# One predicated copy for each level of a six-level pick, over four row tiles where it had two copies over two tiles each

### What does this kernel compute?

```python
x = x + tanh(g_xattn) * attention(layernorm(x), ctx, mask)
xf = layernorm(layernorm(x)) * gamma + beta
tile_idx = argmax(where(in_best_cluster, sign(xf) @ tile_sigs.T, -inf))
x_slice = take_along_axis(xf, DIMS[tile_idx], axis=1)   # 16 features of a token
u = (x_slice - tile_min) / (tile_max - tile_min)
out = zeros.at[:, DIMS[tile_idx]].set(spline(u, tile_idx) * output_scale)
x = x + tanh(g_ffn) * out
```

### Which lines change?

Each of the six levels is one copy over all four row tiles instead of two copies over two tiles each, so the tree has 6 copies where it had 12, and the marks of the chain in this stage fall from 21 to 15. A level waits for the whole level before it, where a half waited for the same half. The last three small statistics stood ahead of the first level's two copies and of the second level's first one; they stand now ahead of the first, the second and the third level.

```diff
-            chain = Chain(dve, v_chain, {0: 11, 1: 3, 2: 5, 3: 21}, NB, made[0], v_apart)
+            chain = Chain(dve, v_chain, {0: 11, 1: 3, 2: 5, 3: 15}, NB, made[0], v_apart)
...
                     rows = normed_rows(st, 3)
-                    ready = [chain.local, chain.local]
+                    ready = chain.local
                     for n in range(6):

                         width = HALF >> n
-                        for h, half in enumerate((slice(0, R // 2), slice(R // 2, R))):
-                            if 2 * n + h < 3:
-                                x1_between(3 + 2 * n + h)
-                            chain.wait(apart=True, value=ready[h])
-                            chain.mark(nc.vector.copy_predicated(
-                                rows[:, half, D - width:D],
-                                KBITS[:, half, n:n + 1].to_broadcast([P, R // 2, width]),
-                                rows[:, half, D - 2 * width:D - width]))
-                            ready[h] = chain.local
+                        if n < 3:
+                            x1_between(3 + n)
+                        chain.wait(apart=True, value=ready)
+                        chain.mark(nc.vector.copy_predicated(
+                            rows[:, :, D - width:D],
+                            KBITS[:, :, n:n + 1].to_broadcast([P, R, width]),
+                            rows[:, :, D - 2 * width:D - width]))
+                        ready = chain.local
                     chain.wait()
                     nc.vector.tensor_copy(XS[:, :, :], rows[:, :, D - DS:D]).then_inc(gathered, 1)
```

### What does the profiler show before the change?

The page is one execution under the profiler, slowest core; times in us unless marked ns, Lnnn a source line. Parts: engine busy times, 40 slices in busy tenths (PEclk is TensorE's granted clock), DMA queues, the critical chain, the costliest instruction groups (busy, mean ns, idle before and its releaser), DMA issues.

```text
span 668.0 us, 10872 instructions
## 1 busy us (share of the span) xinstructions
PE 529.4 (79%) x2920; PEld 330.3 (49%) x2920; DVE 515.0 (77%) x1291; ACT 368.6 (55%) x693; POOL 411.1 (62%) x469
## 2 busy tenths in 40 slices
PE   2997989897988889897979898898747619998830
PEld 1664757565564647464746566574525407211100
DVE  4259798988988898969898798979895864578750
ACT  1666779585766668576958486766726400112110
POOL 2308466766766686856676666858586621357774
PEclk9999899899998999899999698979957655555555
DMA  8503346253434344251624343330302300000000
GB/s 303 185 1 157 127 158 260 109 200 128 158 128 158 126 157 184 113 216 66 253 110 191 126 157 127 158 127 0 127 18 110 126 1 2 3 5 6 7 7 4
DMA packets 19763, 76.81 MB, mean 115 GB/s; under 512 B 6256, under 2 KB 7424, under 8 KB 17664
## 3 DMA queue, kind: packets, MB, share of 16 engines
q1 hardware_dynamic: 17376, 75.73, 29.0%
q0 software_dynamic: 2048, 0.53, 0.4%
q10 hardware_dynamic: 288, 0.00, 0.0%
HBM read 42.17 MB, written 34.08 MB: 114 GB/s over the span
## 4 chain that ended last, share of the span: by engine, by line
PE 39%; DVE 23%; issue 22%; POOL 7%; ACT 6%; DVEq 1%; DMA 1%; ACTq 0%; POOLq 0%
PE PS L899 8%; PE PS L959 5%; PE PS L1054 4%; PE PS L1055 4%; POOL out_dram L633 4%; DVE WV L1277 4%; PE PS L961 4%; PE PS L960 3%; DVE XH L1330 3%; ACT JUNK L734 3%; PE PS L887 2%; PE PS L876 2%; DVE X L1251 2%; PE PS L917 2%; DVE ST L1345 2%
## 5 line engine op out<-in xcount | busy, mean ns | idle before, releaser
L670 ACT ACTIVATE SG<-PS,GB 128x512 f16<-128x512 f32 x128 | 99.0, 777 | 73.1 <-PE PS L899 72.3
L887 PE MATMUL PS<-XT,CT 128*128 128x512 f32 x256 | 132.7, 611 | 1.3 <-ACT XT L670 0.5
L1251 DVE SCALAR_TENSOR_TENSOR X<-PS,COEF,X 128x512 f32<-128x512 f32 x128 | 93.0, 740 | 38.8 <-PE PS L961 38.7
L899 PE MATMUL PS<-IDENT,XH 128*128 128x128 f32 x480 | 82.8, 302 | 25.4 <-POOL XH L593 22.3
L633 POOL DMA_INDIRECT out_dram<-X,IDX x64 | 64.4, 1006 | 52.0 <-DVE X L1499 34.6
L959 PE MATMUL PS<-CTXH,PTH 128*128 128x512 f32 x128 | 67.7, 529 | 32.6 <-DVE PTL L1233 24.2
L1330 DVE COPY_PREDICATED XH<-KBITS,XH 128x1024 f32<-128x1024 int32 (+3 forms) x180 | 88.0, 543 | 0.6
L899 PEld LDWEIGHTS PS<-IDENT,XH 128*128 128x128 f32 x480 | 64.6, 155 | 47.8 <-POOL XH L593 20.3
L1345 DVE BATCH_NORM_STATS2 ST<-X 128x6 f32<-128x512 f32 x128 | 81.7, 682 | 4.2 <-DMA X<-in_x_dram 4.2
L670 ACT ACTIVATE XT<-PS 128x512 f32<-128x512 f32 x128 | 74.2, 600 | 17.7 <-PE PS L876 17.6
L616 POOL TENSOR_SCALAR X<-X,YA,YC 128x1024 f32<-128x1024 f32 x64 | 79.3, 1254 | 5.4 <-POOL YC L607 5.4
(11 more groups left out here) (171 smaller groups left out, 1042.9 us busy)
## 6 DMA issues: line engine op xcount, KB each, us to landing
X<-in_x_dram SPq DMA_DIRECT2D x16, 2048.0 KB, 8.5
out_dram<-X SPq DMA_DIRECT2D x64, 512.0 KB, 2.8
CTX<-in_ctx_dram SPq DMA_DIRECT2D x16, 512.0 KB, 3.8
out_dram<-X,IDX POOLq DMA_INDIRECT x64, 2.1
SLOPE<-L_ffn_spline_slopes_dram SPq DMA_DIRECT2D x1, 64.0 KB, 4.7
XN<-_L_ffn_spline_bases_dram SPq DMA_DIRECT2D x1, 64.0 KB, 2.2
XN<-L_ffn_spline_slopes_dram SPq DMA_DIRECT2D x1, 64.0 KB, 2.2
G<-in_g_xattn_dram ACTq DMA_DIRECT2D x1, 0.5 KB, 2.9
```

The source lines that it names most:

```text
L670: nc.scalar.activation(out, source, function, **more).then_inc(bank_free, 1)
L887: mm = nc.tensor.matmul(SC, CT[:, c, :], XT[:, c % 4, :], start=(c == 0), stop=(c == NC - 1))
L899: last = nc.tensor.transpose(dst[:, i * P:(i + 1) * P], normed_rows(st, 2)[:, i, c * P:(c + 1) * P], IDENT[:, :])
L1251: nc.vector.scalar_tensor_tensor(X1[:, k, i, cols], OB[n % 2], COEF[:, i:i + 1], X[:, k, i, cols], ALU.mult, ALU.add, accum_out=OSUM[:, i, ...
```

### How long did it take before?

| | us |
|---|---|
| time before, median of 3 runs (lowest to highest) | 667.28 (666.7 to 670.49) |
| the profiled execution's own time | 669.8 |
| span of the profiled execution | 668.0 |
| VectorE busy in the span | 515.0 (77%) |
| TensorE matmul busy | 529.4 (79%) |
| GpSimd busy | 411.1 (62%) |
| ScalarE busy | 368.6 (55%) |
| the tree's 180 copies on XH, busy (the 12 copies of the last batch are a group of their own) | 88.0 |

### What happened to the run time?

Change in run time: +5.6%.

The kernel took 708.97 us (median of 6 runs, 704.15 to 710.05) against 670.89 us (666.70 to 674.36) for the kernel before beside it: 1.056 of its time, 95% interval 1.050 to 1.062, or 38 us more. The forecast was 675 us, 667 to 682.

A forecast was written before the change was run, and what follows sets the result against it. The prediction took the loop over batches to be bound by a ring of waits between TensorE and VectorE. Of 0.4 to 1.2 us delay a batch it counted 0.5 us, 8 us over 16 batches, so 675 us, range 667 to 682.

The forecast's parts named there:

- What is gained and lost in the tree: VectorE's six-level copy tree: fewer copies, but halves no longer hide each other's latency; it ends some 0.4 us later.
- 3.1 us: Estimated time of the same elements in five copies, at 1.05 ns an element and 0.2 us a copy.
- five hand-overs of 0.17 us: Waits between the tree's whole-level copies, each now bare, costing up to 0.17 us; with the five copies about 3.7 us.
- The order: Last small statistic, awaited by GpSimd's reciprocal root, stands behind 3072 copied elements a partition instead of 2048: 1.2 us later.
- What the ring of waits feels: Loop where TensorE's readout products and VectorE wait for each other: 0.5 us a batch felt, 8 us in 16 batches.
- The strongest other way: Hand-overs hide behind copies' fixed time and CTXL doesn't yield to the longer copy: 0.4 us fewer a batch, 661 us.
- The direction: Whole kernel: slower at 0.65, same at 0.22, faster at 0.13.

### Why was the prediction wrong?

The main cause of the slowdown: the last small statistic, which GpSimd's power function waits for, stands behind 1024 more copied elements a partition, so the power function starts 1.2 us later (9.26 us instead of 8.07 us behind the key maximum, VectorE's reduction of the keys). TensorE, which transposes the rows normalised by it, starts on them 1.28 us later and stands idle for 2.76 us instead of 1.78 us; its granted clock falls from full (2.4 GHz) to half (1.2 GHz) in nearly every step, and stays there for some 10 us. Of the 38 us lost, the longer chain by itself is 15 us and the clock some 22 us. With TensorE kept busy in this wait by useless transposes, the kernel after took 673.8 us and the kernel before 658.5 us: filling the wait gave back 35 us after the change and 13 us before it.

Point by point:

- *What is gained and lost in the tree.* The prediction took the tree to end some 0.4 us later, because each level now waits bare for the level before it. In the profiles it ended 11.39 us behind the key maximum after and 11.09 us before, 0.30 us later; the five later levels took 3.67 us, where 3.7 us was forecast. So the step was right, though not each of its terms: 3.1 us and five hand-overs of 0.17 us are 3.95 us, and only three of the five are bare. With these five levels as whole copies and the order left as it was, the kernel took 668.1 us against 671.8 us for the kernel before, no loss; with the wait filled in both, 6.0 us more.
- *The order.* It took the last statistic, and with it the power function, to come 1.2 us later. Measured: the power function started 1.19 us later. It also had it right that GpSimd's subtraction CTXL gives way to the longer copy, so that the wait hides nothing: CTXL took 4.40 us beside a 2.47 us copy, 3.24 us beside a 1.31 us copy, 2.35 us at the shortest. With the two statistics moved to the change's places and all twelve copies kept, the kernel took 692.8 us against 671.8 us.
- *What the ring of waits feels* (the part of these delays that comes back in every batch) was the step that failed, twice. First, 0.5 us a batch was chosen between 0.4 and 1.2 us, without an argument; at full clock it was 15.2 us in 16 batches, 0.95 us each, and 1.25 us in a regular step of the loop. There, the step grew by what the transposes of the normalised rows were later by (1.24 us): the later statistic was felt whole. Second, the sum held no term for TensorE's clock, which took some 22 us. The rows for it were in the profile of before: a slice of the page's clock line at 6 to 8 tenths here and there in the loop, and two neighbouring steps of 30.07 us and 32.85 us, the first at a granted clock of 1.00, the second at 0.84. From the second to the twelfth step of the loop, all eleven steps of the kernel after are 2.5 to 3.3 us longer than the same steps with the wait filled; of the kernel before three are, by 1.6 to 2.8 us.
- *The strongest other way*, that CTXL doesn't yield to the longer copy and the hand-overs hide, is refuted by the 4.40 us and by a gap of 0.15 us between whole copies.
- *The direction*, slower, was right, and for reasons that the runs bear out; the size was not.

The Trainium skill, "SBUF — State Buffer", section "Who interferes with whom", says that a VectorE instruction with two SBUF inputs contends with a GpSimd instruction that reads SBUF, and that such contention is an exclusive lock. The trace agrees: GpSimd's CTXL grew by 1.16 us when VectorE's copy beside it grew by 1.16 us.

The Trainium skill, "TensorE: Matmul & The Clock Gate", section "HAM oscillation — how this bites in real kernels", describes a kernel in which a wait for data in every tile makes TensorE start each tile at its lower clock. The traces agree: a fall in nearly every step after the change, and none between 71.5 us and 487 us of the kernel after once its wait was filled.

What stays open: the kernel with only the statistics moved and the kernel with the whole change are 2.6 us apart with the wait filled (671.2 and 673.8 us), but 16 us without (692.8 and 709.0 us). With only the statistics moved, the clock falls for some 10 us in four steps of the loop and for some 3 or 7 us in the others, though in the step looked at the wait is 2.60 us, not far from 2.76 us. Likewise before, two steps with the same wait of 1.78 us had a fall of 10 us and none. With whole copies in the order of before, the wait is again 1.79 us, and nearly every step has a fall of some 3 us. So the length of this one wait doesn't decide alone; what else does wasn't tried.

### What carries over to other kernels?

When an operation that another engine waits for stands among others, a merge of its neighbours moves it: count what stands ahead of it before and after, not only the instructions saved. Where TensorE stands idle ahead of dense work, ask of a delay there not only what it adds but whether the granted clock falls behind it; here, steps of unequal length with unequal clock in the profile of before were the sign that the kernel was near that edge. To tell the clock's share from the delay's, fill the wait with useless matmuls in both kernels and compare these.

### What did the runs show of the hardware that was not expected?

A fall of the clock cost less than the work at half speed would suggest: some 10 us at the lower level made a step 2.8 us longer, where the same work at full speed would save about half of the 10 us. A part of the rest went into a wait that TensorE has in a step at full clock, 1.04 us for VectorE ahead of the third readout product:

```profile
345.74 0.50 PE L959 MATMUL PS<-CTXH,PTH 128*128 128x512 f32 x1 [1.04 <-DVE X L1251]
```

In the step of the kernel after that has the fall there is no such wait; the remainder wasn't followed. Shorter falls cost less, and the shortest nothing: with the two statistics moved, a step with a fall of some 7 us took 31.45 us, where such a step took 29.70 us with the wait filled; with the whole copies alone and the wait filled, steps with a fall of some 3 us were as long as those with none, 30.66 us. And in the kernel before, 14 useless transposes in a wait made each execution 13 us shorter.
